# Turning a strip of probabilities on TensorE: whole transposes or column pieces against the identity

## The chip, the cores and the metric

The kernel runs on one core of a Trainium2 chip. The metric is the device time of one execution in microseconds, lower is better. The core has TensorE (PE, matmuls and their weight loads), VectorE (DVE), ScalarE (ACT), GpSimd (POOL), and SyncE (SP), which here issues all DMAs.

## What is computed

Eight images of 128 channels by 56 x 56 points go through three residual blocks: neighbourhood attention, full attention over all 3136 tokens of an image, and a small linear block. The change lies in the first one. Cut to what matters there:

```python
# h = 16 heads, d = 8, KSZ = 7; x is normalised by groups of channels
q, k, v = split(x @ qkv_w.T);  q = q * d ** -0.5
for a in range(7):
    for c in range(7):
        logits.append(einsum('bhijd,bhijd->bhij', q, window(k, a, c)) + bias(a, c))
attn = softmax(stack(logits, -1), -1)
out = sum(attn[..., t, None] * window(v, t) for t in range(49))
x = x + out @ proj_w.T + proj_b
```

The second block has 8 heads of 16 channels, softmax(q k^T) v over 3136 keys, and the third multiplies by two 128 x 128 weights.

## The kernel before

**Two streams at once.** The kernel runs the full attention of image b while it runs the neighbourhood attention (the "front") of image b + 1. Image 0's front runs alone at the beginning (`ahead == 0`), and image 7's attention has no front beside it. An image's attention is 14 units (2 groups of heads x 7 blocks of 448 queries), and each unit has 25 chunks of 128 keys. In a chunk PE writes four tiles of turned scores (L1198, 448 columns, bf16), each in four pieces of 32 weight columns that go to column groups 0 to 3 of the array (`tile_position=(0, k0)`). ACT takes the exponentials (L1425) from one of three PSUM banks, and PE multiplies the values by them one chunk later (L1213, float32). For the running maxima of a later unit, PE also writes three or four tiles of plain scores a chunk (L1149, bf16), which DVE reduces (L1670) from three other banks.

**The order is fixed by hand.** A `Plan` gives each side task (those of the front, of the projections and norms) a place (chunk, first or second half), and PE calls it from `beside`, after the chunk's first or third score tile. All side tasks beside attention share one PSUM bank, `SIDE_BANK`. So PE waits before each until the one before has been read (`side_read`).

**The front in strips.** An image has 28 strips of two rows. A strip has 14 units, each of 2 x 4 queries by 16 heads, which are the 128 partitions, against a window of 8 x 10 keys (`KEYS = 80`). The scores (L1016) get their bias on DVE, POOL subtracts the maxima and ACT takes exponentials. POOL normalises (L878) and raises `normalised`. Then PE turns the strip (L1023): each unit's 128 queries x 80 keys become 80 keys x 128 queries in PSUM, four units to a bank, in four tasks `turn` of 4, 4, 4 and 2 units. They stand in the first half of four chunks one after another, within a period of 9 chunks. ACT copies each bank to `PT` (L1296), and `values` (L1032) multiplies it by the windows of v in 14 x 4 pieces.

**Neighbours the argument uses.** `across` (L959) multiplies a 128 x 128 weight in four pieces of 32 columns. `v1` (L991) multiplies 4 chunks of 112 tokens, in pieces of 32, 32, 32 and 16 columns, by a weight of 128 columns, all in float32. `turn_max` (L1089) turns 14 columns by one plain matmul with the identity in column group 0. `spread_queries` (L839 when a front runs alone, L848 beside attention) is POOL's part ahead of the scores.

Of the kernel before, what the change touches and what calls it, by code (L numbers as in the profile page):

```python
# [16 lines left out]
P = 128  # L17
# [11 lines left out]
KEYS = WI * WJ  # L29
# [331 lines left out]
def hybrid_block(nc, images, x, consts, qkv_wT, rpb, proj_wT, proj_b, Wq, bq, Wk, bk, Wv, bv, Wo, bo,  # L361
# [8 lines left out]
    with ExitStack() as ctx:  # L370
# [8 lines left out]
        ident, mean_w = C[:, 0:P], C[:, P:2 * P]  # L379
# [59 lines left out]
        PS = ctx.enter_context(nc.psum_tensor("PS", [P, 8, 512], F32))  # L439
# [51 lines left out]
        def of(b, ahead, per, at):  # L491

            return b * per + (ahead * per + at)
# [20 lines left out]
        def strip_buffer(s, ahead):  # L514

            return strip_buffers[s % 2] if ahead else strip_buffers[s % 4]
# [434 lines left out]
        def _(pe):  # L951
            mm = nc.tensor.matmul
# [10 lines left out]
            def side(b, ahead):  # L963
# [56 lines left out]
                def turn(s, c, bank):  # L1020
                    pe.wait_ge(normalised, of(b, ahead, STRIPS, s + 1))
                    for u in range(4 * c, min(4 * c + 4, UNITS)):
                        ins = nc.tensor.transpose(PS[0:KEYS, bank, (u % 4) * P:(u % 4 + 1) * P],  # L1023
                                                  strip_buffer(s, ahead)[:, u, :], ident)
                    ins.then_inc(turned, 1)

                def values(s, bank):
# [64 lines left out]
                def do(task, i, bank):  # L1092
# [10 lines left out]
                    elif task == "scores":  # L1103
                        scores(i // 3, i % 3, bank)
                    elif task == "turn":
                        turn(i // 4, i % 4, bank)
                    elif task == "values":
                        values(i, bank)
# [637 lines left out]
```

## Time and profile before

| | |
|---|---|
| time, median of 3 runs | 8969.56 us (8964.04 to 8975.93) |
| profiled execution | 8970.16 us, span of its instructions 8968.4 us |
| granted TensorE clock, mean | 0.985 of full speed |
| PE busy | 8560.5 us, 95% |
| DVE busy | 7382.0 us, 82% |
| ACT busy | 6653.4 us, 74% |
| POOL busy | 2833.8 us, 32% |
| L1023, matmul records | 2940 + 196 |

Times are microseconds of one profiled execution. PE is busy while any matmul runs; matmuls are pipelined and overlap, and their ends are modelled, so the distance between starts tells more than a duration. PEld is the load of the weights, which overlaps PE. A shape such as `128*80 128x128 f32` is 128 rows by 80 columns of weights, and then partitions by elements of the operand that moves.

### The profile page before, as it was taken

What the parts mean: (1) busy time and instruction counts of PE and PEld (TensorE: products, weight loads), DVE (VectorE), ACT (ScalarE), POOL (GpSimd) and SP (SyncE); (2) the same over time, 40 slices, a digit from 0 to 9 for tenths busy, and PEclk for the clock granted to TensorE, in tenths of its full rate; (3) what the DMA queues carried; (4) which work ended last, traced back from release to release, by engine and by line L of the source; (5) the groups of instructions that cost most, each with busy time, mean ns of one, the idle gap of its engine ahead of it and who ended that gap; (6) DMA issues with size and microseconds to landing.
All of it is one profiled execution on the core that took longest, in us unless ns stands there. A gap on an engine that the chain in (4) does not pass through costs nothing.

```text
span 8968.4 us, 389859 instructions
## 1 busy us (share of the span) xinstructions
PE 8560.5 (95%) x173512; PEld 4493.3 (50%) x173512; DVE 7382.0 (82%) x12442; ACT 6653.4 (74%) x14241; POOL 2833.8 (32%) x2805
## 2 busy tenths in 40 slices
PE   5789999999999999999999999999999999999998
PEld 3445544555445554455554554545555455445543
DVE  5578888888788887888878887888878888789985
ACT  2367777777777777777777777777777777778877
POOL 5514431244412443034330444304442144420000
PEclk8899999999999999999999999999999999999999
DMA  1120101201011010110002001020101200011000
GB/s 45 35 55 21 27 19 28 48 19 28 26 39 30 21 28 24 43 29 20 25 26 54 19 23 26 24 52 17 26 26 28 48 16 24 26 28 31 9 10 8
DMA packets 312025, 253.99 MB, mean 28 GB/s; under 512 B 97244, under 2 KB 303052, under 8 KB 308300
## 3 DMA queue, kind: packets, MB, share of 16 engines
q1 hardware_dynamic: 310348, 229.05, 10.5%
q8 instruction: 1367, 22.40, 1.1%
q14 instruction: 310, 2.54, 0.1%
HBM read 136.82 MB, written 78.05 MB: 24 GB/s over the span
## 4 chain that ended last, share of the span: by engine, by line
PE 83%; DVE 5%; issue 5%; ACT 3%; POOL 2%; DMA 1%; SPq 0%; POOLq 0%; ACTq 0%; DVEq 0%
PE PS L1213 22%; PE PS L1149 22%; PE PS L1198 20%; PE PS L959 6%; PE PS L1016 5%; PE PS L1023 4%; PE PS L1032 2%; DVE block_max L1670 2%; ACT PB L1425 1%; PE PS L1008 1%; ACT tail L1343 1%; DVE NM L1548 1%; PE PS L991 0%; PE PS L1062 0%; POOL SC L872 0%
## 5 line engine op out<-in xcount | busy, mean ns | idle before, releaser
L1670 DVE TENSOR_REDUCE block_max<-PS 128x1 f32<-128x512 f32 (+1 forms) x9632 | 6132.2, 683 | 988.3 <-PE PS L1149 915.2
L1425 ACT ACTIVATE PB<-PS 128x448 f32<-128x448 f32 (+1 forms) x11200 | 5369.2, 546 | 1472.6 <-PE PS L1198 1451.9
L1198 PE MATMUL PS<-QP,KP 99*32 99x448 bf16 x43904 | 4313.0, 354 | 70.1 <-ACT PB L1425 43.4
L1149 PE MATMUL PS<-KP,QP 96*32 96x512 bf16 (+1 forms) x43904 | 4010.1, 355 | 34.6 <-issue 25.2
L1213 PE MATMUL PS<-PB,VA 128*32 128x448 f32 x22400 | 2703.1, 540 | 8.9 <-issue 7.3
L1198 PEld LDWEIGHTS PS<-QP,KP 99*32 99x32 bf16 x43904 | 1412.2, 97 | 1287.8 <-issue 484.7
L1149 PEld LDWEIGHTS PS<-KP,QP 96*32 96x32 bf16 x43904 | 1289.0, 96 | 1459.5 <-issue 537.1
L1213 PEld LDWEIGHTS PS<-PB,VA 128*32 128x32 f32 x22400 | 787.6, 111 | 398.0 <-issue 14.1
L872 POOL TENSOR_TENSOR SC<-SC,NM 128x1120 f32<-128x1120 f32 x210 | 432.8, 2061 | 1749.1 <-DVE NM L1548 1749.1
L848 POOL TENSOR_TENSOR QB<-Qn,C 128x896 f32<-128x896 f32 x392 | 661.2, 1706 | 11.9 <-ACT Qn L1284 11.9
L894 POOL CAST shift_parts<-shift 14x128 bf16<-14x128 f32 x112 | 31.3, 280 | 1773.7 <-ACT shift L1336 1773.7
L1296 ACT ACTIVATE PT<-PS 80x512 f32<-80x512 f32 (+1 forms) x896 | 479.3, 540 | 149.3 <-PE PS L1023 148.4
L1016 PE MATMUL PS<-KR,QB 128*32 128x80 f32 x21952 | 545.9, 234 | 27.6 <-DVE VS L1587 5.8
L1016 PEld LDWEIGHTS PS<-KR,QB 128*32 128x32 f32 x21952 | 474.9, 109 | 165.1 <-DVE VS L1587 27.6
L1539 DVE TENSOR_TENSOR SC<-PS,nat_bias 128x80 f32<-128x80 f32 (+3 forms) x1050 | 370.4, 386 | 189.2 <-PE PS L1016 89.2
L1023 PE MATMUL PS<-C,SC 128*80 128x128 f32 x2940 | 484.8, 283 | 37.2 <-ACT SD L1315 9.4
L1023 PEld LDWEIGHTS PS<-C,SC 128*80 128x80 f32 x2940 | 271.7, 119 | 381.0 <-issue 223.1
L862 POOL TENSOR_TENSOR PVM<-PVM 128x224 f32<-128x224 f32 x224 | 148.5, 663 | 936.7 <-ACT PVM L1304 936.0
L878 POOL TENSOR_TENSOR SC<-SC,SUMS 128x1120 f32<-128x1120 f32 x210 | 433.2, 2063 | 0.8
L854 POOL TENSOR_TENSOR HS<-SC 128x560 f32<-128x560 f32 x196 | 271.2, 1384 | 390.0 <-ACT SC L1290 390.0
L907 POOL TENSOR_TENSOR normed<-tail 128x448 f32<-128x448 f32 x112 | 127.8, 1141 | 691.5 <-ACT tail L1345 691.5
L1304 ACT ACTIVATE PVM<-PS,C 128x112 f32<-128x112 f32 x896 | 243.1, 354 | 119.7 <-PE PS L1032 119.3
(114 smaller groups left out, 4714.7 us busy)
## 6 DMA issues: line engine op xcount, KB each, us to landing
QP<-q_dram SPq DMA_DIRECT2D x672, 56.0 KB, 2.1
VP<-vT_padded SPq DMA_DIRECT2D x448, 70.0 KB
k_dram<-k_parts SPq DMA_DIRECT2D x56, 336.0 KB, 3.0
KP<-k_dram SPq DMA_DIRECT2D x336, 56.0 KB, 2.1
q_dram<-q_parts SPq DMA_DIRECT2D x56, 336.0 KB, 2.7
KP<-k_dram SPq DMA_DIRECT2D x48, 392.0 KB, 6.1
VA<-v_dram SPq DMA_DIRECT2D x16, 816.0 KB, 4.5
vT_padded<-SC SPq DMA_DIRECT2D x112, 112.0 KB
```

Source lines behind the costliest of these rows:

```text
L848: ins = G.tensor_tensor(dst, src, m, ALU.mult)
L872: G.tensor_tensor(sc, sc, m, ALU.add).then_inc(shifted, 1)
L878: G.tensor_tensor(sc, sc, r, ALU.mult).then_inc(normalised, 1)
L959: ins = mm(PS[at:at + 32, bank, 0:n], weights[:, at:at + 32], rhs, start=True, stop=True, tile_position=(0, at))
L1016: ins = mm(PS[r, bank, (u - u0) * KEYS:(u - u0 + 1) * KEYS], QB[:, u, r], KR[:, :, u * QJ:u * QJ + WJ], start=True, stop=True, tile_positi ...
L1023: ins = nc.tensor.transpose(PS[0:KEYS, bank, (u % 4) * P:(u % 4 + 1) * P], strip_buffer(s, ahead)[:, u, :], ident)
L1149: ins = mm(PS[at:at + QT, bank, n * width:(n + 1) * width], QP[0:ROWS, Q_SLOTS[k % AUNITS], t:t + QT], KP[0:ROWS, g, t // BLK, keys], star ...
L1198: ins = mm(PS[k0:k0 + 32, bank, 0:BLK], KP[0:ROWSM, k // NBLK, h, c * P + k0:c * P + k0 + 32], QP[0:ROWSM, Q_SLOTS[k], h * BLK:(h + 1) * B ...
L1213: ins = mm(PS[32 * h:32 * h + 32, SUM_BANK, 0:BLK], VA[:, g, at:at + 32], exp_buffer(k, c)[:, h, :], start=(c == 0), stop=(c == CHUNKS - 1 ...
L1296: S.activation(PT[0:KEYS, u0:u1, :].rearrange("p u e -> p (u e)"), PS[0:KEYS, bank, 0:(u1 - u0) * P], ACT.Copy).then_inc(turned_read, 1)
L1425: S.activation(exp_buffer(k, c)[0:n, h, :], PS[0:n, at % ST_BANKS, 0:BLK], ACT.Exp, scale=float(ADIM) ** -0.5).then_inc(exp_done, 1)
L1670: V.tensor_reduce(block_max[:, k % 2, queries.start:queries.stop, j], tile, AX.X, ALU.max).then_inc(max_read, 1)
```

## The change

`turn` no longer calls the transpose. For each unit it takes the 80 key columns in pieces of 32, 32 and 16 as weights and multiplies them by the identity as a plain float32 matmul, each piece in its own column group, into the PSUM partitions that the transpose wrote. The result, its place, the waits and the semaphore stay, and no other task is touched.

```diff
                 def turn(s, c, bank):
                     pe.wait_ge(normalised, of(b, ahead, STRIPS, s + 1))
                     for u in range(4 * c, min(4 * c + 4, UNITS)):
-                        ins = nc.tensor.transpose(PS[0:KEYS, bank, (u % 4) * P:(u % 4 + 1) * P],
-                                                  strip_buffer(s, ahead)[:, u, :], ident)
+                        for k0 in range(0, KEYS, 32):
+                            k1 = min(k0 + 32, KEYS)
+                            ins = mm(PS[k0:k1, bank, (u % 4) * P:(u % 4 + 1) * P], strip_buffer(s, ahead)[:, u, k0:k1],
+                                     ident, start=True, stop=True, tile_position=(0, k0))
                     ins.then_inc(turned, 1)
```

## Rows read from the trace of the kernel before

**Rows 1.** The page: busy time, share, instructions; granted clock in 40 slices.
```profile
span 8968.4 us, 389859 instructions
PE 8560.5 (95%) x173512; PEld 4493.3 (50%) x173512; DVE 7382.0 (82%) x12442; ACT 6653.4 (74%) x14241; POOL 2833.8 (32%) x2805
...
PEclk8899999999999999999999999999999999999999
```

**Rows 2.** The page: the chain that ended last, by line.
```profile
PE PS L1213 22%; PE PS L1149 22%; PE PS L1198 20%; PE PS L959 6%; PE PS L1016 5%; PE PS L1023 4%; PE PS L1032 2%; DVE block_max L1670 2%; ACT PB L1425 1%; PE PS L1008 1%; ACT tail L1343 1%; DVE NM L1548 1%; PE PS L991 0%; PE PS L1062 0%; POOL SC L872 0%
```

**Rows 3.** Busy time by stretch: front alone, and a middle image.
```profile
core 0: us, PE busy (x) PEld busy (x) DVE busy (x) ACT busy (x) POOL busy (x), PEclk, DMA share, GB/s
0.00:450.00 450.00, 283.96 (x7808) 193.43 (x7812) 259.66 (x453) 144.91 (x304) 246.90 (x258) 0.82 0.16 40
...
2582.00:3648.00 1066.00, 1040.69 (x21338) 542.31 (x21324) 894.05 (x1513) 814.85 (x1744) 363.78 (x353) 1.00 0.12 28
```

**Rows 4.** Waits of PE, 2582 to 3648: us in total, times, longest.
```profile
PE PS L1032 <- DVE X L1616: 4.3, 1, 4.3
PE PS L1198 <- ACT PB L1425: 3.6, 8, 0.9
...
PE PS L1023 <- ACT SD L1315: 1.3, 5, 0.7
...
PE PS L1149 <- DVE block_max L1670: 0.7, 2, 0.4
```

**Rows 5.** Instructions of L1023: duration ns min/median/max, first and last start, form.
```profile
L1023 PE MATMUL PS<-C,SC x2940: 272/273/436, 80.9 to 7960.8; 128*80 128x128 f32 x196
...
L1023 PE MATMUL PS<-C,PB x196: 269/273/434, 103.8 to 432.9; 128*80 128x128 f32 x196
```

**Rows 6.** Timeline of PE around two turns: start, us from first to last, group.
```profile
3001.34 0.36 PE L1198 MATMUL PS<-QP,KP 99*32 99x448 bf16 x4
3001.53 0.39 PE L1149 MATMUL PS<-KP,QP 96*32 96x512 bf16 x4
3001.75 0.36 PE L1198 MATMUL PS<-QP,KP 99*32 99x448 bf16 x4
3002.04 0.63 PE L1023 MATMUL PS<-C,SC 128*80 128x128 f32 x4
3002.61 0.40 PE L1149 MATMUL PS<-KP,QP 96*32 96x512 bf16 x4
...
3004.82 0.36 PE L1198 MATMUL PS<-QP,KP 99*32 99x448 bf16 x4
3005.11 0.42 PE L1023 MATMUL PS<-C,SC 128*80 128x128 f32 x2
3005.46 0.40 PE L1149 MATMUL PS<-KP,QP 96*32 96x512 bf16 x4
```

**Rows 7.** Timeline of PE around a v1 task.
```profile
1636.92 1.07 PE L991 MATMUL PS<-W_qkv,XN 128*32 128x128 f32 x32 [0.36 <-DVE XN L1523]
1637.79 0.42 PE L1149 MATMUL PS<-KP,QP 96*32 96x512 bf16 x4
```

**Rows 8.** Timeline of PE at a turn_max, and L1089's durations (ns).
```profile
3019.91 0.38 PE L1149 MATMUL PS<-KP,QP 96*32 96x512 bf16 x3
3019.92 0.38 PE L1089 MATMUL PS<-C,row_max 128*14 128x128 f32 x2
...
L1089 PE MATMUL PS<-C,row_max x224: 271/272/421, 472.1 to 8886.2; 128*14 128x128 f32 x112
```

**Rows 9.** Timeline of PE at a values task.
```profile
3010.09 1.11 PE L1032 MATMUL PS<-PT,VP 96*32 96x32 f32 x110
3011.02 0.38 PE L1149 MATMUL PS<-KP,QP 96*32 96x512 bf16 x1
```

**Rows 10.** Waits of PE, 0 to 450.
```profile
PE PS L1008 <- POOL QB L839: 94.2, 22, 9.5
```

## The prediction

> **What bounds the kernel now.** I read the page first. TensorE (PE) is busy 95% of the span, VectorE (DVE) 82%, and the granted clock is at its upper level, 2.4 GHz, in nearly all slices [rows 1]. The chain that ended last lies 83% on PE, and the line to be changed, L1023, holds 4% of it [rows 2]. The stretches come next. In a middle image (1066 us) PE is busy 1040.69 us, DVE 894, ACT 815, POOL 364, at clock 1.00, so PE has 25 us of idle time per image. In the first 450 us, where image 0's front runs alone, PE is busy only 284 us [rows 3]. The waits of that middle image tell whether PE's idle time could swallow extra work. Attention scores waited 3.6 us for ACT's exponentials and 0.7 us for DVE's maxima, and the longest single wait (4.3 us) hangs on another side task [rows 4]. So in seven images out of eight PE's own stream sets the time, and what counts is how long PE's column groups are held.
>
> **What is removed.** The trace has 2940 + 196 = 3136 transposes (8 images x 28 strips x 14 units) [rows 5]. They run in four turns a strip, of 4, 4, 4 and 2 units. I price a turn by starts, since PE's ends are modelled. A score tile of L1198 normally gives way after 0.19 us (3001.34 to 3001.53). Before a turn it takes 0.29 (3001.75 to 3002.04, and again 3004.82 to 3005.11), so the turn starts 0.10 us late. It then holds PE for 0.57 us with 4 units (3002.04 to 3002.61) and for 0.35 us with 2 (3005.11 to 3005.46) [rows 6]. That is 0.67 and 0.45 us in all, and the two differ by 0.11 us a unit, about 128 columns at two cycles each. The 0.10 us is what it costs to go from four 32-column groups to one 80-column array. A strip costs 3 x 0.67 + 0.45 = 2.46 us, and the 7 x 28 = 196 strips that run beside attention cost 482 us.
>
> **What is added.** Each unit becomes three plain matmuls of 32, 32 and 16 weight columns, in column groups 0, 1 and 2. The trace shows that a float32 matmul is recorded as two passes. A turn of 4 units is then 24 passes and 24 weight loads, where it had 4 and 4. Two rows price a pass. The nearest is v1 (L991): 4 chunks x 4 pieces of 32, 32, 32 and 16 columns, with the same 128 moving columns and the same float32. It is 32 passes, and the next work starts 0.87 us after it (1636.92 to 1637.79) [rows 7]. The other is turn_max (L1089), one piece in one group. Its two passes span 0.38 us where one lasts 0.272, so they start 0.11 us apart, while three pieces of L1149 start at the same moment in the other groups [rows 8]. Hence a group needs 0.107 us for a pass of 128 columns, with one group at work or with four, and groups run side by side. A turn of 4 units puts 4 x 2 = 8 passes on each of groups 0, 1 and 2, exactly what v1 puts on each group. I take v1's 0.87 us, and half of it, 0.435, for 2 units (lower bound 8 and 4 passes of 0.107: 0.86 and 0.43; upper bound 0.90 and 0.47, if a turn's edge costs 0.03 more). That the fourth group stays idle gains nothing, since the next block needs all four. The late start of 0.10 us goes away, as every neighbour is a 32-column tile too. A strip costs 3 x 0.87 + 0.435 = 3.045 us.
>
> **The sum.** 3.045 - 2.46 = +0.585 us a strip, x 196 = **+115 us**. Four smaller terms follow.
> - Turns that begin after an idle stretch of PE, where the late start was covered. In the middle image there are few, the most frequent being 5 after ACT's L1315 [rows 4]. I estimate 15 of its 112 turns, which do not win the 0.10 us back: 15 x 0.10 x 7 = +10 us (0 to +20).
> - Extra PE time lets ACT and DVE catch up. What it can save is the wait for them, 3.6 + 0.7 = 4.3 us an image [rows 4], at most 30 us in seven. I take -10 us, since only some of these waits follow a turn.
> - Image 0's front alone. There PE waited 94.2 us for POOL's L839 [rows 10] and is busy 63% [rows 3]. That idle time hides the 28 strips, and I take 0. Without the cover it is 28 x 0.585 / 0.82 = +20 us.
> - The turn's reader (ACT L1296, PT) starts later by the longer turn. The next side task waits for it, but between them lie several attention tiles on PE, about 1 us or more, against 0.2 us. I take 0. Nothing is moved on ACT, DVE, POOL or SP, and no wait is added.
>
> Instruction issue is the remaining check. A turn's 24 passes in 0.87 us are one per 36 ns. The values task (L1032, 32 columns) issues 110 passes with their loads in 0.93 us, before the next tile begins (3010.09 to 3011.02), 8.5 ns each [rows 9]. Neither the sequencer nor a 32-column weight load binds at 36 ns. The Trainium skill (TensorE: Matmul & The Clock Gate, "Wait — 56ns, not 53.3ns?") says that without hardware decode the sequencer spends about 62 ns on each matmul. By that page, as an estimate, a turn of 24 would take 1.49 us and the kernel would lose over 500 us; the row of 8.5 ns contradicts it here.
>
> Total +115 + 10 - 10 + 0 = +115 us. The profiled execution took 8970.16 us (span 8968.4 and 1.8 around it), 0.6 us from the median of 8969.56. I predict 8970 + 115 = **9085 us**, +1.3%.
>
> **Rivals.**
> 1. *A pass costs a share of something common, not its group's time (faster).* v1's 32 passes in 0.87 us are also 27 ns each. Were that the price whatever the groups, 24 passes would take 0.65 and 12 passes 0.33 us, a strip 2.28 against 2.46, and 196 strips would win 35 us: 8935 us. It decides once a turn of 4 takes less than about 0.67 us. Against it stands turn_max, whose lone pair is 0.107 us apart with a single group at work [rows 8]. Chance 0.07.
> 2. *The time is hidden.* DVE is busy 84% of an image, and PE's 25 us of idle time times seven is 175 us, more than 115. If the other engines really pace the loop at each bank, the longer turn only shortens waits, and the result is 8970 to 9000. Against it stands that only 4.3 us an image is waited for ACT and DVE in the score tiles [rows 4]. Chance 0.07, of which 0.06 within 0.2%.
> 3. *The three pieces of a unit do not overlap (much slower).* With six passes one after another a unit takes 0.64 us, a strip 8.96, and the sum is 6.5 x 196 = +1274 us: 10240 us. v1 speaks against it, whose four pieces do overlap. Chance 0.03. The Trainium skill (Perfetto Trace Analysis, "Transposes") asks for transpose instructions in place of standard matmuls, because they skip the arithmetic, and its TensorE page ("Terms") calls the transpose mode four times faster for float32. By that factor a unit would cost 4 x 0.11 = 0.44 us, a strip 6.16, and the sum would be about +725 us, an estimate; the rows above make the ratio about two (0.213 to 0.11), in the same direction.
>
> **How the numbers follow.** My forecast, a turn held for its group's eight passes, has a chance of 0.83. At its lower end turns take 0.86 and 0.43 us, (3.01 - 2.46) x 196 = +108, no idle start costs anything and 30 us of waits are saved: +78, 9048 us. At its upper end turns take 0.90 and 0.47 us, (3.17 - 2.46) x 196 = +139, with 20 for idle starts and 20 for the uncovered front: +179, 9149 us. All small terms at one end at once are unlikely, so I cut the top to 9130; the bottom reaches towards the hidden case, to 9025. The range 9025 to 9130 leaves out about 2 in 10. About 0.2% is what a measurement of this kernel tells from no change. Slower by more than that: 0.83 + 0.01 + 0.03 = 0.87; within: 0.06; faster: 0.07.
>
> **What would show it.** In the profile after, the turn's line has some 18,800 matmul records of 128*32 and 128*16, about 270 ns each, where L1023 had 3136. From a turn's first start to the next tile there are 0.87 us (4 units) and 0.43 (2), and the L1198 tile before it gives way after 0.19 us, not 0.29. Pieces of the next tile in group 3 start while the turn still runs. PE's busy time in a middle image stays near 97 or 98% and the image takes about 1082 us, not 1066. DVE's and ACT's busy time stays, with more waits for PE. I am wrong if a turn takes 0.65 us (rival 1), if it takes 0.87 but the image grows by less than 5 us (rival 2), or if starts within a unit lie 0.1 us apart piece after piece (rival 3).

## The result

The kernel with column pieces takes 9098.39 us (median of 4 runs, 9090.85 to 9106.13) against 8971.36 us for the kernel before, a ratio of 1.0142 with a 95% interval of 1.0125 to 1.016. It is slower by 127 us, 1.4%; I had forecast +115 us (9085, range 9025 to 9130). The profiled execution took 9106.13 us, 136 more than the one before.

The page of the changed kernel, as far as it answers to [rows 1, 2]:

```profile
span 9104.3 us, 421219 instructions
PE 8728.1 (96%) x189192; PEld 5385.4 (59%) x189192; DVE 7388.8 (81%) x12442; ACT 6641.3 (73%) x14241; POOL 2835.6 (31%) x2805
...
PE PS L1215 23%; PE PS L1151 21%; PE PS L1200 19%; PE PS L1025 6%; PE PS L959 6%; PE PS L1016 5%; PE PS L1034 2%; DVE block_max L1672 2%; ACT PB L1427 1%; PE PS L1008 1%; ACT tail L1345 1%; PE PS L991 1%; PE PS L1064 0%; DVE NM L1550 0%; POOL SC L872 0%
```

DVE, ACT and POOL work as long as before. PE has 15,680 matmul records more, and the turn's line (now L1025) went from 4% to 6% of the chain. Below it all lines are two higher than before: L1198 is L1200, L1149 is L1151, L1213 is L1215. The instructions of L1025, to be held against [rows 5] (duration ns min/median/max, first and last start, forms seen in a sample):

```profile
L1025 PE MATMUL PS<-C,SC x17640: 270/272/423, 79.6 to 8096.7; 128*32 128x128 f32 x140, 128*16 128x128 f32 x59
...
L1025 PE MATMUL PS<-C,PB x1176: 269/273/422, 101.6 to 436.3; 128*32 128x128 f32 x138, 128*16 128x128 f32 x58
```

That is 17640 + 1176 = 18816 records, six a unit. The timeline of PE around two turns, the first with 4 units and the next with 2. The 2-unit one is the same turn as the second of [rows 6], and the 4-unit one the same as the first:

```profile
3047.68 0.36 PE L1200 MATMUL PS<-QP,KP 99*32 99x448 bf16 x3
3047.88 0.83 PE L1025 MATMUL PS<-C,SC 128*32 128x128 f32 x18
3048.44 0.39 PE L1151 MATMUL PS<-KP,QP 96*32 96x512 bf16 x1
3048.53 0.39 PE L1025 MATMUL PS<-C,SC 128*32 128x128 f32 x6
3048.67 0.35 PE L1200 MATMUL PS<-QP,KP 99*32 99x448 bf16 x1
3048.75 0.49 PE L1151 MATMUL PS<-KP,QP 96*32 96x512 bf16 x4
...
3050.95 0.36 PE L1200 MATMUL PS<-QP,KP 99*32 99x448 bf16 x3
3051.15 0.39 PE L1025 MATMUL PS<-C,SC 128*32 128x128 f32 x6
3051.28 0.39 PE L1151 MATMUL PS<-KP,QP 96*32 96x512 bf16 x1
3051.37 0.39 PE L1025 MATMUL PS<-C,SC 128*32 128x128 f32 x6
3051.50 0.35 PE L1200 MATMUL PS<-QP,KP 99*32 99x448 bf16 x1
3051.58 0.49 PE L1151 MATMUL PS<-KP,QP 96*32 96x512 bf16 x4
```

The turn now starts 0.20 us after the tile before it (3047.68 to 3047.88; it was 0.29) and holds groups 0 to 2 for 0.87 us (3047.88 to 3048.75; it was 0.57 for the whole array). With 2 units it holds them for 0.43. One piece of the next tile (3048.44, x1) starts 0.31 us ahead of the other three. I take it for that of group 3, which has nothing to do in a turn: over the turns of 4 units, the median number of pieces that come ahead of the turn's last pass is one here, two in e1 below, where groups 2 and 3 have nothing to do, and none in e2, where every group has a piece. From one turn to the next this period takes 3.27 us (3047.88 to 3051.15) where it took 3.07 (3002.04 to 3005.11 in [rows 6]).

These two turns do not wait. One that does, in the kernel before:

```profile
3024.16 0.46 PE L1198 MATMUL PS<-QP,KP 99*32 99x448 bf16 x4
3024.79 0.63 PE L1023 MATMUL PS<-C,SC 128*80 128x128 f32 x4 [0.16 <-DVE XL L1575]
3025.35 0.40 PE L1149 MATMUL PS<-KP,QP 96*32 96x512 bf16 x4
```

and the same turn in the changed kernel:

```profile
3072.38 0.46 PE L1200 MATMUL PS<-QP,KP 99*32 99x448 bf16 x4
3073.01 0.85 PE L1025 MATMUL PS<-C,SC 128*32 128x128 f32 x18 [0.16 <-DVE XL L1577]
...
3073.90 0.49 PE L1151 MATMUL PS<-KP,QP 96*32 96x512 bf16 x4
```

Here both turns start 0.63 us after the tile before, as they wait for DVE's read of the shared bank. The late start of 0.10 us lay inside that wait, so the pieces win nothing back: from the tile before to the tile after, 1.19 us became 1.52, +0.33, where the turn without a wait went from 0.86 to 1.07, +0.21.

Over all strips I compared the two traces chunk by chunk, from the first exponential of an attention chunk to the first of the next (seven images). Chunks with a turn of 4 units became 0.235 us longer on the mean, those with a turn of 2 units 0.020 us shorter, and all others differ by under 0.02 on the mean. A strip becomes 3 x 0.235 - 0.020 = 0.685 us longer, and 196 strips 134 us, of the 136 by which the profiled executions differ. Of the 784 turns, 182 start in the old trace more than 0.305 us after the record before them, against a usual 0.284. I call these the waiting turns. At the median the 133 of 4 units among them became +0.33 us longer, and the turns of 4 units that do not wait +0.21.

### The profile page after: what moved, and what is told of

Same layout as the page of the kernel before. It is cut to its first block, busy times and chain, and to the rows that moved or that the text cites. A ratio compares the mean times of both kernels' runs of the same rounds, so it can differ in the third digit from the quotient of the medians.

```text
span 9104.3 us, 421219 instructions
## 1 busy us (share of the span) xinstructions
PE 8728.1 (96%) x189192; PEld 5385.4 (59%) x189192; DVE 7388.8 (81%) x12442; ACT 6641.3 (73%) x14241; POOL 2835.6 (31%) x2805
## 4 chain that ended last, share of the span: by engine, by line
PE 84%; issue 5%; DVE 5%; ACT 3%; POOL 2%; DMA 0%; SPq 0%; POOLq 0%; ACTq 0%; DVEq 0%
PE PS L1215 23%; PE PS L1151 21%; PE PS L1200 19%; PE PS L1025 6%; PE PS L959 6%; PE PS L1016 5%; PE PS L1034 2%; DVE block_max L1672 2%; ACT PB L1427 1%; PE PS L1008 1%; ACT tail L1345 1%; PE PS L991 1%; PE PS L1064 0%; DVE NM L1550 0%; POOL SC L872 0%
## 5 line engine op out<-in xcount | busy, mean ns | idle before, releaser
L1200 PE MATMUL PS<-QP,KP 99*32 99x448 bf16 x43904 | 4810.4, 354 | 73.4 <-ACT PB L1427 42.5
L1151 PE MATMUL PS<-KP,QP 96*32 96x512 bf16 (+1 forms) x43904 | 4486.7, 355 | 30.3 <-issue 21.7
L1215 PE MATMUL PS<-PB,VA 128*32 128x448 f32 x22400 | 2908.7, 540 | 5.1 <-issue 4.4
L1200 PEld LDWEIGHTS PS<-QP,KP 99*32 99x32 bf16 x43904 | 1734.5, 97 | 1190.3 <-issue 438.1
L1151 PEld LDWEIGHTS PS<-KP,QP 96*32 96x32 bf16 x43904 | 1547.8, 97 | 1102.1 <-DVE block_max L1672 371.7
L1215 PEld LDWEIGHTS PS<-PB,VA 128*32 128x32 f32 x22400 | 933.7, 111 | 317.4 <-issue 19.1
L1025 PE MATMUL PS<-C,SC 128*32 128x128 f32 (+1 forms) x17640 | 827.9, 274 | 31.8 <-ACT Qn L1286 7.0
L1025 PEld LDWEIGHTS PS<-C,SC 128*32 128x32 f32 (+1 forms) x17640 | 664.9, 105 | 227.2 <-ACT SD L1317 26.5
```

Source lines behind the costliest of these rows:

```text
L1025: ins = mm(PS[k0:k1, bank, (u % 4) * P:(u % 4 + 1) * P], strip_buffer(s, ahead)[:, u, k0:k1], ident, start=True, stop=True, tile_position= ...
L1151: ins = mm(PS[at:at + QT, bank, n * width:(n + 1) * width], QP[0:ROWS, Q_SLOTS[k % AUNITS], t:t + QT], KP[0:ROWS, g, t // BLK, keys], star ...
L1200: ins = mm(PS[k0:k0 + 32, bank, 0:BLK], KP[0:ROWSM, k // NBLK, h, c * P + k0:c * P + k0 + 32], QP[0:ROWSM, Q_SLOTS[k], h * BLK:(h + 1) * B ...
L1215: ins = mm(PS[32 * h:32 * h + 32, SUM_BANK, 0:BLK], VA[:, g, at:at + 32], exp_buffer(k, c)[:, h, :], start=(c == 0), stop=(c == CHUNKS - 1 ...
```

## The experiments

All ran beside the kernel before, and where the text says "against the pieces kernel" it means 9098 us.

**e1_two_pieces: fewer passes, the same load of the fullest group.**

```diff
-                        for k0 in range(0, KEYS, 32):
+                        for k0 in range(0, 64 if ahead else KEYS, 32):
...
-                    S.activation(PT[0:KEYS, ...], PS[0:KEYS, ...],
+                    keys = 64 if ahead else KEYS
+                    S.activation(PT[0:keys, ...], PS[0:keys, ...],
```

> Beside attention the third piece of every unit (keys 64 to 79) is left out, and ACT copies 64 rows instead of 80; those keys keep older values. A turn of 4 units has 16 passes instead of 24. Theory A (a turn holds PE for the passes of its most loaded column group, 8 x 0.107 us, however many groups take part): nothing changes against the pieces kernel, 9098 us within 15 us. Theory B (each pass costs a share of something common, 36 ns as measured over a turn of 0.88 us): a third of the turn goes, 0.29 us a turn of 4 and 0.14 us a turn of 2, so 1.0 us a strip and about 200 us in all, 8900 us.

Measured: 9114.86 us (9091 to 9119), ratio 1.0149 (1.0132 to 1.0166), where the pieces kernel has 1.0142 (1.0125 to 1.016). The median lies 16 us above 9098, just outside the 15 that I allowed and far from theory B's 8900. Beside attention the kernel leaves out the turning of keys 64 to 79. A third of the passes is gone and no time with them; the chunks with a turn of 4 are 0.230 us longer than in the kernel before, where they were 0.235 with three pieces.

**e2_four_pieces: more passes, the same load of the fullest group.**

```diff
+                        ins = mm(PS[96:128, bank, (u % 4) * P:(u % 4 + 1) * P], strip_buffer(s, ahead)[:, u, KEYS - 32:KEYS],
+                                 ident, start=True, stop=True, tile_position=(0, 96))
```

> A fourth piece is added to every unit (keys 48 to 79 once more) in column group 3, whose result nobody reads: 32 passes instead of 24 in a turn of 4. Theory A (most loaded group): the same time as with three pieces, 9098 us, at most 20 us more because group 3 can no longer start on the next tile early. Theory B (common cost of a pass): 0.29 us more a turn of 4, about +200 us, 9300 us.

Measured: 9106.12 us, ratio 1.0149 (1.0133 to 1.0164). Eight more passes a turn cost next to nothing; chunks with a turn of 4 are 0.243 us longer than in the kernel before. Together with e1 this decides for the column groups: 16, 24 and 32 passes, eight of them in the fullest group each time, make such a chunk 0.230, 0.235 and 0.243 us longer. Rival 1 of the prediction (27 ns a pass, whatever its group) is excluded.

**e3_group_by_group: the same passes in another order.**

```diff
-                    for u in range(4 * c, min(4 * c + 4, UNITS)):
-                        for k0 in range(0, KEYS, 32):
-                            k1 = min(k0 + 32, KEYS)
+                    for k0 in range(0, KEYS, 32):
+                        k1 = min(k0 + 32, KEYS)
+                        for u in range(4 * c, min(4 * c + 4, UNITS)):
                             ins = mm(...)
```

> The same 24 passes in another order: the piece of group 0 for all four units, then that of group 1, then that of group 2. Theory A1 (passes are issued in program order and only about one pass per group waits ahead of its group): the groups work almost one after another, a turn of 4 takes 2.2 to 2.5 us instead of 0.88 and a turn of 2 about 1.1 instead of 0.44, some 5 us more a strip, about +950 us, 10050 us. Theory A2 (each group has a queue of its own that is deep enough): nothing changes, 9098 us within 15 us.

Measured: 9515.54 us, ratio 1.0605 (1.0589 to 1.0621), +417 us against the pieces kernel. Both theories missed: the groups neither work one after another nor freely. PE around a turn of 4 units:

```profile
3044.63 0.36 PE L1200 MATMUL PS<-QP,KP 99*32 99x448 bf16 x4
3044.83 1.63 PE L1025 MATMUL PS<-C,SC 128*32 128x128 f32 x21
...
3046.61 0.49 PE L1151 MATMUL PS<-KP,QP 96*32 96x512 bf16 x4
```

The turn holds the array for 1.78 us (3044.83 to 3046.61) where 8 passes of 0.109 us take 0.87. In the single records of this turn five passes of group 0 have started, one each 0.109 us, when the first pass of group 1 starts 0.006 us after the fifth; group 2 follows 0.47 us later again. Three passes of group 0 are then still to start, so about three can wait in one group while those behind them in the program reach theirs. The chunk with a turn of 2 units, with four passes a group, stays as long as with the first order (0.032 us shorter than in the kernel before).

**e4_whole_plain: a plain matmul over the whole array.**

```diff
-                        for k0 in range(0, KEYS, 32):
-                            k1 = min(k0 + 32, KEYS)
-                            ins = mm(PS[k0:k1, ...], strip_buffer(s, ahead)[:, u, k0:k1],
-                                     ident, start=True, stop=True, tile_position=(0, k0))
+                        ins = mm(PS[0:KEYS, ...], strip_buffer(s, ahead)[:, u, :],
+                                 ident, start=True, stop=True)
```

> One plain float32 matmul of 80 weight columns a unit with the identity, over the whole array instead of pieces in column groups: two passes a unit. It separates the price of plain matmul against transpose from the price of changing between the 32-column groups and the whole array. Theory A (a pass of 128 columns takes 0.107 us in either arrangement, and the change of arrangement costs 0.10 to 0.12 us a turn unless PE was waiting anyway): against the pieces kernel +0.10 us on the three turns in four that start without a wait, 590 turns, +60 to +70 us, about 9163 us. Rival C (the pieces gained nothing by staying in column groups, the late start of a turn is only its first weight load): the same as the pieces kernel, 9098 us. Rival D (the whole array runs a pass without the overlap of loads that the groups have): a unit takes 0.3 us or more, over +250 us.

Measured: 9274.58 us, ratio 1.0337 (1.0321 to 1.0352), +176 us against the pieces kernel, between theories A and D. PE around a turn of 4 units (L1023 has its old number here):

```profile
3046.27 0.40 PE L1149 MATMUL PS<-KP,QP 96*32 96x512 bf16 x4
3046.49 0.38 PE L1198 MATMUL PS<-QP,KP 99*32 99x448 bf16 x4
3046.80 1.10 PE L1023 MATMUL PS<-C,SC 128*80 128x128 f32 x8
3047.83 0.40 PE L1149 MATMUL PS<-KP,QP 96*32 96x512 bf16 x4
```

The turn starts late again (0.31 us here, 0.283 at the median over all turns, as with transposes) and holds PE for 1.03 us. Eight passes start 0.118 us apart, and the next tile starts 0.20 us after the last of them. In the column groups the pitch is 0.109 and the next tile follows one pitch after. So leaving the 32-column groups costs at both ends, 0.10 us ahead and 0.08 to 0.09 behind, and 0.01 us a pass. The chunk of a turn of 4 took 0.465 us more than with transposes at the median, whether the turn waited or not (+0.465 and +0.466). That is the control for the waiting turns: where both kernels use the whole array, waiting makes no difference; where one of them doesn't, it costs 0.12 us. The plain float32 pass is not slower than a transposing one (0.118 to 0.121 us a start); there are two of them a unit, where the transpose needs one.

**e5_pieces_for_two: transposes for 4 units, pieces for 2.**

```diff
+                        if c < 3:
+                            ins = nc.tensor.transpose(PS[0:KEYS, ...], strip_buffer(s, ahead)[:, u, :], ident)
+                            continue
                         for k0 in range(0, KEYS, 32):
```

> Turns of 4 units go back to transposes, the turn of 2 units keeps its three column pieces. Theory A (8 passes of 0.109 us against 0.67 us for four transposes, but 4 passes of 0.109 us against 0.45 for two, with a late start of 0.10 us that comes back only where the turn does not wait): between the exponentials of such a chunk 0.02 us less than before on the mean, 0.07 less where the turn does not wait and 0.11 more where it does; -4 us over 196 strips, 8967 us, which the timing cannot tell from no change but the trace can. Rival (the loss is spread over the period of a strip and not tied to the turns of 4): more than a quarter of the pieces kernel's +127 us stays, 9000 us or more.

Measured: 8966.57 us, ratio 0.9999 (0.999 to 1.0008), no change. The whole loss lies in the turns of 4. But the small gain wasn't there: those chunks are 0.013 us longer on the mean (0.012 shorter without a wait, where 0.07 was expected, and 0.09 longer with one). By the timelines of [rows 6] and of the pieces kernel, a turn of 2 without a wait takes 0.64 us from the tile before to the tile after as transposes (3004.82 to 3005.46) and 0.63 as pieces (3050.95 to 3051.58), which fits the 0.012. The 0.020 by which these chunks were shorter in the pieces kernel is absent once the turns of 4 are transposes again, so it came with those; how was not tested.

**e6_bf16_pieces: a quarter of the streaming.** `tops` is the upper half of each float32 of the strip, read in place as bf16.

```diff
+                            w, one = (tops[s % 2], ident16[:, :]) if ahead else (strip_buffer(s, ahead), ident)
-                            ins = mm(PS[k0:k1, ...], strip_buffer(s, ahead)[:, u, k0:k1], ident, ...)
+                            ins = mm(PS[k0:k1, ...], w[:, u, k0:k1], one, ...)
```

> Beside attention the three pieces read only the upper half of each float32 probability, as bf16 in place (stride of 4 bytes), and multiply a bf16 identity: the probabilities are cut to 8 bits of mantissa, no instruction is added on another engine. Theory A (a group is held for passes; a bf16 matmul is one pass of 128 columns at one cycle each, 0.053 us, a quarter of the float32 piece): a turn of 4 takes 0.22 us and one of 2 0.11, a strip 0.77 us against 2.46 with transposes, up to -330 us against the kernel before, 8640 us; DVE is busy 895 us of an image and would be at 86%, so some of it may turn into waits for DVE and ACT: 8640 to 8730. Rival (weight loads bound a short pass, or a strided read of weights is slow): a pass takes 0.11 us or more, a turn of 4 0.44, and the gain is at most 180 us, 8790 or more.

Measured: 8803.26 us, ratio 0.9817 (0.9802 to 0.9832), -165 us against the kernel before, half of the bound of 330. That is outside the 8640 to 8730 of theory A and in the rival's range, but not by the rival's cause. The pass was forecast rightly: over all turns of 4 units 0.182 us lie between the first start and the last, and 0.05 to the next tile, 0.23 us in all. Strided weights cost nothing that shows. But the chunks of those turns are only 0.225 us shorter, not 0.44. A middle image's stretch has PE busy 1030.87 of 1066 us and DVE 912.35 (1040.69 and 894.05 in [rows 3]), and PE waits more often for ACT and DVE than in [rows 4] (its waits over the same stretch: us in total, times, longest):

```profile
PE PS L1209 <- ACT PB L1436: 7.5, 18, 1.1
PE PS L1043 <- DVE X L1627: 4.3, 1, 4.3
PE PS L1160 <- DVE block_max L1681: 3.3, 11, 0.7
```

These waits do not add up to the missing 165 us. Over the seven images PE stands idle 247 us, against 180 in the kernel before and 172 in the pieces kernel. The modelled end of a tile covers many waits, so I count starts too. I add up by how much the score tiles of L1198 (here L1209) and the turns begin later, after the record before them, than the median for that pair of lines, where it is over 0.05 us. That makes 220 us in all, against 110 in the kernel before and 127 in the pieces kernel. The 110 us more would be two thirds of what went missing; this is a count and not an experiment, and the rest stays open.

**e7_two_bf16_parts: both halves of the float32.** POOL takes the upper half off the normalised strip and writes the rest as bf16 (`low`, in the buffer of the halved sums). Before it halves the sums of the next strip, POOL now waits for the turns that read this buffer. PE adds the two parts up in PSUM.

```diff
+                    wait(pool, turned, of(b, ahead, 4 * STRIPS, 4 * s))
...
+                    G.tensor_tensor(sc, sc, r, ALU.mult).then_inc(parted, 1)
+                    pool.wait_ge(parted, of(b, 0, STRIPS, s + 1))
+                    G.tensor_tensor(low, sc, tops[s % 2], ALU.subtract).then_inc(normalised, 1)
...
+                        for part in range(2 if ahead else 1):
+                            for k0 in range(0, KEYS, 32):
+                                k1 = min(k0 + 32, KEYS)
+                                w, one = ((tops[s % 2], low)[part], ident16[:, :]) if ahead else (strip_buffer(s, ahead), ident)
+                                ins = mm(PS[k0:k1, ...], w[:, u, k0:k1],
+                                         one, start=(part == 0), stop=(part == 1 or not ahead), tile_position=(0, k0))
```

> Beside attention each probability goes in two bf16 parts: the upper half in place, and the rest, which POOL computes in one more operation of about 2.06 us a strip into the sums' buffer; both parts are multiplied by a bf16 identity and added up in PSUM. Two passes of 0.053 us a piece: a turn of 4 takes 0.44 us and one of 2 0.22, a strip 1.53 against 2.46, -0.93 x 196 = -180 us against the kernel before, 8790 us. Rival (POOL's extra operation and the new wait of the halved sums for the turn before make the strip late, and PE waits): POOL is busy 34% of an image and there are four chunks between the normalised strip and its first turn, so at most 50 us come back, 8840; over 8900 if the chain of the strip is what sets the time.

Measured: 8852.62 us, ratio 0.9868 (0.9855 to 0.9882): 115 us faster than the kernel before and 246 faster than the pieces kernel. The instructions of its turns beside attention:

```profile
L1041 PE MATMUL PS<-ident,SC x8232: 216/219/233, 625.3 to 7840.6; 128*32 128x128 bf16 x175, 128*16 128x128 bf16 x21
...
L1041 PE MATMUL PS<-ident,HS x8232: 217/219/230, 625.3 to 7840.6; 128*32 128x128 bf16 x146, 128*16 128x128 bf16 x50
```

A turn of 4 holds the groups 0.46 us (0.405 between first and last start and 0.05 after it, the median of 588 turns), as expected, with the same number of passes as the float32 pieces, 24, each half as long: eight in the fullest group, where e6 has four and holds it 0.23 us. Of theory A's 180 us 65 did not come, somewhat more than the 50 that the rival allowed. The rival's cause does not show: POOL waited 187 us for the turns' passes at its halved sums, but none of PE's waits at a turn beside attention names POOL. By the count of late starts used for e6, this kernel has 164 us against 110 in the kernel before. Those 54 us would be most of the 65; this too is a count.

## Why the prediction was right

- *What bounds the kernel*: right. The added PE time came through in full. The 10 us that I let ACT and DVE give back are not there: over seven images the chunks without a turn became 2 us shorter in all.
- *The turn's new price* (0.87 us from v1 [rows 7], half for 2 units): right to 0.01 us, 3047.88 to 3048.75. v1 has the same eight passes a group.
- *The old price* (0.67 and 0.45): right for turns that do not wait, +0.21 measured against +0.20.
- *Which turns win the late start back*: this term was too small. I took 15 of 112 turns an image from the idle times of PE and +10 us. The 15 were the waits that the trace shows as idle time. There are 26 waiting turns (182 in seven images). The 133 of 4 units each cost 0.12 us more than the others of their size at the median (0.08 on the mean), the 49 of 2 units 0.18 us more (0.15 on the mean). In all that is +25 us by the medians and +18 by the means. Much of that waiting is not idle time in the trace, because the modelled end of the tile before (0.36 us after its start) covers it. I should have counted starts later than 0.29 us after L1198, not the rows of [rows 4].
- *Sum*: 115 without the two terms, +18 to +25 and 0 for them, makes 133 to 140, against 134 chunk by chunk and 127 by the medians of the runs. My two terms, +10 and -10, cancelled; the real ones do not, so the forecast was some 20 us too low by the trace.
- *Image 0's front alone*: taken as 0. Image 1's front begins at 542.0 us in the kernel before. It begins at 546.3 in the changed kernel and at 544.7 in e1, whose lone front is the same, +3 to +4 us, so most of the 20 was covered.
- *Rival 1* falls by e1 and e2. *Rival 2*, the hidden time, falls by the chunks, of which those with a turn of 4 became longer by as much as their turns did. *Rival 3* did not happen in this order of the passes, but e3 shows that it depends on the order.
- The Trainium skill's rule (Perfetto Trace Analysis, "Transposes") to use transposes and not standard matmuls held for the turns of 4 in float32: +0.21 us for one without a wait in pieces, +0.465 over the whole array. For the turns of 2, pieces made no difference to the time (e5, ratio 0.9999). It did not hold for e7, whose standard matmuls in bf16 made the kernel 115 us faster; here the measurement decides.
- The factor of four for float32 (the Trainium skill, TensorE: Matmul & The Clock Gate, "Terms") did not hold: e4 shows passes of equal length, two of them against one.
- *The image*: the 1066 us that I called a middle image are only the stretch of [rows 3]. The images are 1088 us apart in the kernel before and 1107 in the changed one, +19 us against the +16 that I gave. In the same stretch PE is now busy 1041.29 us, 97.7%, within the 97 to 98% expected.

## What to carry to other kernels

Price a matmul in column groups by the passes of its fullest group, not by the number of instructions: a third more or a third fewer passes made no difference that the times show, and one float32 pass of 128 columns held its group for 0.109 us. Changing between 32-column groups and the whole array cost about 0.1 us at each end of a block. That is worth removing only around short blocks, and the part ahead of the block only where PE was not waiting there anyway. When PE sets the time and the operand allows it, halve the passes' length instead: two bf16 parts took 0.46 us where the float32 pieces took 0.87, and made the kernel 1.3% faster than the transposes. They keep about 16 of the 24 bits of a float32's mantissa. Transposes of the bf16 parts over the whole array were not run, so how much of that gain needs the column groups stays open.

## What the hardware showed that I had not expected

- Column groups drift apart: a group with no piece in a turn began the next tile 0.31 us ahead of the others (one piece ahead with one idle group, two with two, none with none).
- Program order bounds this. With eight passes for one group in a row, the next group's first pass started with the fifth (e3). With four passes a group in a row, in the turns of 2 units, the order cost nothing.
- A bf16 weight read at every second element, in place in a float32 tile, loads no slower: 95 ns at the median for L1041's loads from SC, 97 for those from the compact tile.
